# Attention value matmuls in uneven pieces: three of about 344 columns behind three of every four chunks

## What was changed

The constant `LAST_COLS` becomes `PAIR_COLS`, and `pv_last`, which handled the last two batches in three pieces, becomes `pv_piece`, which handles any pair of batches so. Batches 0 and 1 now run behind the chunks 4, 5 and 6, batches 2 and 3 behind 8 to 10, batches 4 and 5 behind 12 to 14; the chunks 7, 11 and 15 have no value piece, as chunk 3 before. The last pair stays behind the chunks 0 to 2 of the next unit. The number of matmuls and their columns stay the same in total.

```
--- before.py
+++ after.py
@@ -37,7 +37,7 @@
 NBATCH = KT // BATCH
 PV_AT = 1
 LATE = 2
-LAST_COLS = (0, 344, 688, 2 * QB)
+PAIR_COLS = (0, 344, 688, 2 * QB)
 PBUFS = 16
 STBUFS = 3
 VCOL = 2 * D
@@ -532,11 +532,11 @@
                 if hi == QB:
                     last.then_inc(pv_done, 1)
 
-            def pv_last(s, t, n):
-
-                lo, hi = LAST_COLS[n:n + 2]
-                for b in range(NBATCH - LATE, NBATCH):
-                    at = QB * (b - (NBATCH - LATE))
+            def pv_piece(s, t, pair, n):
+
+                lo, hi = PAIR_COLS[n:n + 2]
+                for b in (2 * pair, 2 * pair + 1):
+                    at = QB * (b % 2)
                     if max(lo, at) < min(hi, at + QB):
                         if lo <= at:
                             pv_ready(s, b)
@@ -555,14 +555,12 @@
                     if maxima:
                         max_scores(s, t, j)
 
-                    if j % 2 == PV_AT:
-                        b, half = j // BATCH - LATE, j // 2 % 2
-                        if b >= 0 and exp:
-                            if half == 0:
-                                pv_ready(s, b)
-                            pv_cols(t, b, half * (QB // 2), (half + 1) * (QB // 2))
-                        if prev and j // 2 < len(LAST_COLS) - 1:
-                            pv_last(s - 1, 1 - t, j // 2)
+                    if j % 2 == PV_AT and j // 2 % 4 < len(PAIR_COLS) - 1:
+                        pair, n = j // 8 - 1, j // 2 % 4
+                        if pair >= 0 and exp:
+                            pv_piece(s, t, pair, n)
+                        if pair < 0 and prev:
+                            pv_piece(s - 1, 1 - t, NBATCH // 2 - 1, n)
 
             step(-1, 0, exp=False, prev=False)
 
@@ -579,8 +577,8 @@
                 step(i, 1)
             step(63, 0, maxima=False)
             step(63, 1, maxima=False)
-            for n in range(len(LAST_COLS) - 1):
-                pv_last(127, 1, n)
+            for n in range(len(PAIR_COLS) - 1):
+                pv_piece(127, 1, NBATCH // 2 - 1, n)
 
             for n in range(TILES):
                 pe.wait_ge(oT_loaded[n // QT], KH * DMA)
```

## The program it belongs to

```
def _L0_attn_ref(x, Wqkv, bqkv, Wout, bout):      # x 1 x 4096 x 256, 16 heads of 16
    ...
    q, k, v = (qkv[..., :HD], qkv[..., HD:2 * HD], qkv[..., 2 * HD:])
    scores = jnp.einsum('bqhd,bkhd->bhqk', q, k) / jnp.sqrt(jnp.float32(HD))
    attn = jax.nn.softmax(scores, axis=-1)
    out = jnp.einsum('bhqk,bkhd->bqhd', attn, v).reshape(b, s, e)
    return out @ Wout + bout
...
xn = _layernorm(x, axis=-1)
x = x + _L0_attn_ref(xn, ...) + _L0_ffn_ref(xn, ...)   # the second: 8 experts, each token to one
```

## Where the time went without the edit

| | |
|---|---|
| time, median of 3 runs | 3012.46 us (3011.34 to 3012.86) |
| the profiled execution's own time | 3007.73 us |
| its span | 3005.9 us |
| TensorE matmul busy | 2894.9 us (96%) |
| VectorE busy | 2552.5 us (85%) |
| ScalarE busy | 2377.4 us (79%) |
| GpSimd busy | 584.4 us (19%) |
| L811, maximum of one chunk, 2048 times | 2361.2 us, 1212 ns each |
| L690, exponential, 4096 times | 2191.6 us, 599 ns each |
| L530, value matmuls, 16384 | 1287.8 us |
| L503 and L512, score matmuls, 4096 each | 1266.6 and 1307.2 us |

### One profiled run, no edit

The page is one execution under the profiler, slowest core; times in us unless marked ns, Lnnn a source line. Parts: engine busy times, 40 slices in busy tenths (PEclk is TensorE's granted clock), DMA queues, the critical chain, the costliest instruction groups (busy, mean ns, idle before and its releaser), DMA issues.

```text
span 3005.9 us, 98048 instructions
## 1 busy us (share of the span) xinstructions
PE 2894.9 (96%) x26610; PEld 1162.9 (39%) x26610; DVE 2552.5 (85%) x2663; ACT 2377.4 (79%) x4498; POOL 584.4 (19%) x1530
## 2 busy tenths in 40 slices
PE   6999999999999999999999999999999999889998
PEld 3413333333333333333333333333333333378887
DVE  5689999999999999999999999999999999221111
ACT  5259999999999999999899999999999999612221
POOL 0002222222222222222111111111111111112331
PEclk9879999999999999999999999999999999999999
DMA  6313333333333333333323233333232323355553
GB/s 196 82 35 63 60 61 63 63 62 61 62 63 63 63 63 63 63 63 63 62 62 63 63 63 63 63 63 62 60 61 63 63 61 64 84 213 197 207 218 119
DMA packets 310716, 246.63 MB, mean 82 GB/s; under 512 B 249105, under 2 KB 286231, under 8 KB 292503
## 3 DMA queue, kind: packets, MB, share of 16 engines
q1 hardware_dynamic: 303770, 229.91, 33.7%
q0 software_dynamic: 6912, 16.28, 1.5%
HBM read 186.77 MB, written 27.04 MB: 71 GB/s over the span
## 4 chain that ended last, share of the span: by engine, by line
PE 46%; DVE 30%; issue 13%; POOL 5%; SPq 4%; POOLq 1%; DMA 1%; DVEq 0%; ACT 0%; ACTq 0%
DVE chunk_max L811 27%; PE pv L530 16%; PE st L503 14%; PE ring L612 5%; PE st L623 5%; PE ring L512 2%; PE ring L473 2%; POOL v_unit L940 1%; SPq L351 1%; PE st L446 1%; DMA o_in<-pv_sb 1%; POOLq L63 1%; POOL shift_rest L953 1%; POOL max_parts L955 1%; DVE inv_sum L818 1%
## 5 line engine op out<-in xcount | busy, mean ns | idle before, releaser
L690 ACT ACTIVATE big<-st 128x512 f32<-128x512 f32 x4096 | 2191.6, 599 | 272.5 <-PE st L503 185.6
L811 DVE TENSOR_REDUCE chunk_max<-ring 128x1 f32<-128x1024 f32 x2048 | 2361.2, 1212 | 20.2 <-PE ring L512 8.1
L512 PE MATMUL ring<-keys,queries 48*128 48x512 f16 x4096 | 1307.2, 394 | 14.9 <-DVE chunk_max L811 13.1
L530 PE MATMUL pv<-big,v_unit 128*32 128x256 f32 x16384 | 1287.8, 392 | 29.8 <-POOL v_unit L940 28.4
L503 PE MATMUL st<-queries,keys 51*128 51x512 f16 x4096 | 1266.6, 382 | 5.5 <-ACT big L690 0.8
L503 PEld LDWEIGHTS st<-queries,keys 51*128 51x128 f16 x4096 | 311.8, 93 | 914.6 <-issue 864.4
L530 PEld LDWEIGHTS pv<-big,v_unit 128*32 128x32 f32 x16384 | 340.1, 108 | 686.0 <-issue 675.5
L512 PEld LDWEIGHTS ring<-keys,queries 48*128 48x128 f16 x4096 | 388.8, 111 | 99.6 <-issue 56.9
L967 POOL TENSOR_TENSOR o_pairs<-o_in 128x256 f32<-128x256 f32 x128 | 93.6, 731 | 1316.1 <-DMA o_in<-pv_sb 1316.1
L710 ACT ACTIVATE big<-ring,b_sb 128x256 f32<-128x256 f32 x184 | 77.1, 471 | 241.1 <-PE ring L612 241.1
L612 PE MATMUL ring<-big,v_all 128*128 128x256 f32 x736 | 164.4, 382 | 0.8 <-DVE big L900 0.8
(11 more groups left out here) (96 smaller groups left out, 745.6 us busy)
## 6 DMA issues: line engine op xcount, KB each, us to landing
keys<-k_parts SPq DMA_DIRECT2D x256, 256.0 KB
v_all<-w SPq DMA_DIRECT2D x46, 1024.0 KB, 6.8
keys<-k_parts SPq DMA_DIRECT2D x256, 128.0 KB
o_in<-pv_sb SPq DMA_DIRECT2D x1024, 32.0 KB, 2.1
queries<-q_parts SPq DMA_DIRECT2D x256, 32.0 KB
queries<-max_parts SPq DMA_DIRECT2D x384, 1.0 KB
x_sb<-x SPq DMA_DIRECT2D x4, 1024.0 KB, 9.4
token_rows<-wide SPq DMA_DIRECT2D x4, 1024.0 KB, 4.6
```

What stands on the lines that cost most here:

```text
L512: ins = nc.tensor.matmul(ring[:, c % 2, half, :], queries[0:SPLIT_ROWS, t, qt:QB:QT], keys[0:SPLIT_ROWS, t, kc * KCHUNK + half * 512:kc * ...
L530: last = nc.tensor.matmul(pv[c:c + VCOL, lo:hi], v_unit[:, t, j, :], probs[:, j % PBUFS, lo:hi], start=(j < 4 and lo == 0), stop=(j >= KT ...
L690: nc.scalar.activation(probs[:, j % PBUFS, :], st[:, j % STBUFS, :], ACT.Exp, scale=0.25).then_inc(st_taken, 1)
L811: nc.vector.tensor_reduce(chunk_max[:, t, c // NKC, c % NKC:c % NKC + 1], ring[:, c % 2, :, :].rearrange("p a b -> p (a b)"), axis=X_AXIS, ...
```

## A guess before measuring

TensorE, ScalarE and VectorE were taken to run at almost one pace, with VectorE starving after the value tile's wait. A 0.45 us delay less 0.20 won back nets 0.25 us over 126 units: 31 us slower, 3044 us, range 3000 to 3068.

## Measured

New time over old: 1.036, so slower.

The changed kernel takes 3120.6 us against 3012.7 us for the kernel before, measured beside it: ratio 1.036 (95% interval 1.035 to 1.038), 108 us slower. The matmuls and their columns are the same in number, and the granted TensorE clock is too (0.983 of full speed before, 0.982 now).

The account below looks back on a forecast made before the run.

Parts of the forecast that it names:

- A group of four chunks costs 3 x 1.27 + about 0.6 = 4.4 us of TensorE instead of 4.5, a small saving: TensorE alone, over four chunks with one lacking a value piece: 4.4 us instead of 4.5.
- The loss hangs on the first group, behind the wait for the value tile: At a unit's fifth chunk, three longer pieces follow the wait for v_unit: net loss 0.25 us per unit.
- VectorE starves behind the long pieces and wins back 0.02 us per chunk: Maxima of three chunks arrive 0.15, 0.30 and 0.45 us later; VectorE regains 0.20 us over the remaining ten chunks.
- Work saved at the unit's end, by the chunk without a piece, is waited away: Before the unit's first value piece: TensorE's saving is lost waiting for v_unit, so no gain.
- The rival outcome: Twelve evenly loaded chunks run at VectorE's 1.10 us instead of 1.12: 30 us less, 2982 us; chance of faster 0.25.

## Afterwards

### Why the prediction was right in direction, and wrong in its mechanism and size

**The main cause.** The change makes the kernel 108 us slower (3120.6 against 3012.7 us) because in a chunk without a value piece TensorE issues four score blocks in a row into three buffers, and the fourth must wait for the first one's exponential. ScalarE is idle when the first block comes, so nothing queued there adds to it; the bare way through one buffer is 1.16 us from the first block to the fourth, where issuing them needs 0.66. With a value piece in every chunk TensorE has work for that time. The wait costs 0.50 us and the chunk without a piece saves 0.24 of TensorE's own time (an estimate: four chunks at 3 x 1.27 + 0.44 = 4.25 us without the wait, against 4.49), so a group of four chunks takes 4.75 us instead of 4.49: 0.26 us more in each of the first two groups of the three that changed in a unit of 16 chunks. The third, with the unit's boundary, loses about 0.36, where a block waits after only two others: it takes 5.24 us (1525.04 to 1530.28), and 4.88 in the kernel before, between these two rows:

```profile
1620.13 0.64 PE L530 MATMUL pv<-big,v_unit 128*32 128x256 f32 x8
...
1625.01 0.79 PE L530 MATMUL pv<-big,v_unit 128*32 128x344 f32 x8
```

The sum, 0.88 us, agrees with the measured lengthening of a unit, 18.94 to 19.81 us.

**What shows it.** Shortening each exponential from 598 to 384 ns gave the changed kernel 82 us and the kernel before 12 us. Shortening each maximum from 1217 to 692 ns left a unit of the changed kernel at 19.81 us. With pieces of 298, 298, 298 and 130 columns, so that the fourth chunk has a small one, the changed kernel took 3038.8 us. With both exponential and maximum halved the distance between the two kernels was 11 us, 2991 against 2980, and with the exponential alone 40 us; the second wait, behind the first, is the ring buffer's for VectorE.

**Point by point.**

- *A group of four chunks costs 3 x 1.27 + about 0.6 = 4.4 us of TensorE instead of 4.5, a small saving.* This step failed, and the size of the result with it: 3120.6 us lies far above the range of 3000 to 3068. The 1.27 us was right. The term of about 0.6 us for the chunk without a piece measured 4.75 - 3 x 1.27 = 0.94 us, of which 0.44 is TensorE's own work and 0.50 the wait for a score buffer. Nothing was asked of the buffers between TensorE and ScalarE, and a saving was forecast where each group lost 0.26 us. The trace of before held the answer, since it has one chunk without a piece in every unit:

```profile
1608.58 0.77 PE L530 MATMUL pv<-big,v_unit 128*32 128x336 f32 x8
1609.29 0.39 PE L503 MATMUL st<-queries,keys 51*128 51x512 f16 x1
...
1610.45 0.37 PE L503 MATMUL st<-queries,keys 51*128 51x512 f16 x1
```

  These are the last piece, the first and the fourth block behind it in the kernel before: the same 1.16 us. There it costs little: the piece after it waits for the value tile anyway, and with exponential and maximum both halved this stretch took 4.88 us against 5.01.
- *The loss hangs on the first group, behind the wait for the value tile (`v_unit`); 0.25 us per unit.* Wrong. With only that group in three uneven pieces the kernel lost 40 of the 108 us; the other groups have the same wait and lose about as much each. That the first group's own loss, 4.76 - 4.49 = 0.27 us, is near the 0.25 forecast is luck, as its cause is another.
- *VectorE starves behind the long pieces and wins back 0.02 us per chunk.* Its idle time ahead of the maxima did rise, from 20.2 to 60.2 us in the whole kernel, but that is not what costs the time: with maxima of 692 ns VectorE had about half a microsecond to spare in each chunk, and the steady unit kept its 19.81 us. VectorE does stand close behind, though: with the exponential alone halved, the ring block became the late one and held the fourth block at 1.03 us instead of 0.95.
- *Work saved at the unit's end, by the chunk without a piece, is waited away.* No gain came of it, as forecast, but it was not neutral either: the stretch with that chunk became 0.36 us longer.
- *The rival outcome, faster at 2982 us, with TensorE ahead and VectorE at 1.10 us per chunk.* It needed TensorE to run ahead in the chunk without a piece. Three score buffers do not let it.

So the direction was right and its reason mostly not: the forecast of 31 us stood on VectorE's starving in one group, and the 108 us came from the wait for a score buffer in three.

The Trainium skill, page Perfetto Trace Analysis, section Optimization Strategy, says that the same gap repeating on the engine that should be saturated can mean that SBUF or PSUM is short for the next tile. The trace agrees: the 1.16 us stands in every group of four chunks, and what holds the fourth block is that only three score buffers exist. That a fourth buffer would remove the loss is not shown; it was not tried.

### What to carry to other kernels

A work item that fills the gap between two others is not only work: it covers the time that a buffer needs to come free. Before moving such items together, take the distance from a block to the first one that reuses its buffer (here 1.16 us, block, exponential and semaphores) and see that the work left between the two is at least as long; the total per period says nothing about it. Here three engines have nearly the same load, and the uneven pieces on one let its neighbour run dry in one place (ScalarE's idle time ahead of the exponentials rose from 272.5 to 380.7 us) and blocked TensorE in the next; neither loss was given back.

### What the runs showed of the hardware that was not expected

The way through a score buffer is longer than the exponential in it: 1.16 us from the start of one block to the start of the block that reuses its buffer, with an exponential of 0.60 us; with one of 0.38 us it is 0.95 us. So about 0.57 us stand beside the exponential: 0.39 us for the matmul itself by its row, and the rest, about 0.18 us, for the handing over between the engines.
